# Centering moved from the rows of h to the rows of e, and the last eight tiles finished tile by tile, in a two-hop graph layer

**Trace summary.** How to read it: one execution, slowest core, us unless ns; L and a number is a source line. 1 busy time by engine, 2 the same in 40 slices (tenths; PEclk the granted TensorE clock), 3 DMA queues, 4 the chain that set the end, 5 groups by cost and what they waited for, 6 DMA issues and landing times.

```text
span 389.7 us, 12437 instructions
## 1 busy us (share of the span) xinstructions
PE 373.7 (96%) x5826; PEld 221.8 (57%) x5826; DVE 289.6 (74%) x339; ACT 60.0 (15%) x157; POOL 39.6 (10%) x50
## 2 busy tenths in 40 slices
PE   4997999999999999999999999999999999999992
PEld 4663456645654664466456536644664574467982
DVE  6999359965982989398569829883985799298546
ACT  5511300400040013004000400220040004002221
POOL 4746600000000000000000000000000000000055
PEclk9999999999999999999999999999999999999999
DMA  8999999995993899299759939992996699200012
GB/s 273 390 386 382 387 385 385 384 386 200 388 386 143 295 387 384 68 394 386 255 193 387 385 119 333 386 359 84 391 387 226 224 387 385 89 2 2 5 57 81
DMA packets 55603, 108.39 MB, mean 278 GB/s; under 512 B 2528, under 2 KB 3552, under 8 KB 55552
## 3 DMA queue, kind: packets, MB, share of 16 engines
q1 hardware_dynamic: 54976, 107.49, 75.6%
q10 hardware_dynamic: 448, 0.05, 0.1%
q0 software_dynamic: 128, 0.07, 0.1%
HBM read 106.29 MB, written 1.31 MB: 276 GB/s over the span
## 4 chain that ended last, share of the span: by engine, by line
PE 88%; SPq 6%; DMA 3%; DVE 1%; ACT 1%; issue 0%
PE v_sum L571 41%; PE h_sum L600 32%; PE h_sum L627 8%; SPq L194 5%; DMA work<-adj_dram 3%; PE h_sum L614 2%; PE v_sum L614 2%; PE v_flip L579 1%; SPq L191 1%; PE h_sum L671 1%; PE v_sum L671 1%; PE v_sum L627 0%; PE h_sum L697 0%; DVE fin L510 0%; DVE h_acc L474 0%
## 5 line engine op out<-in xcount | busy, mean ns | idle before, releaser
L407 DVE STREAM_TRANSPOSE work<-work 128x1024 f32<-128x1024 f32 x200 | 227.6, 1207 | 0.0
L571 PE MATMUL v_sum<-work,e 128*64 128x256 f32 x1600 | 178.8, 381 | 1.6 <-DMA work<-adj_dram 1.6
L571 PEld LDWEIGHTS v_sum<-work,e 128*64 128x64 f32 x1600 | 112.6, 137 | 67.1 <-issue 10.0
L600 PE MATMUL h_sum<-work,v_rep 32*64 32x512 f32 x2304 | 125.9, 589 | 0.6 <-ACT v_rep L340 0.6
L600 PEld LDWEIGHTS h_sum<-work,v_rep 32*64 32x64 f32 x2304 | 51.3, 132 | 70.5 <-issue 69.8
L421 DVE TENSOR_TENSOR h_acc<-h_sum,h_acc 128x512 f32<-128x512 f32 (+1 forms) x64 | 31.2, 550 | 72.1 <-PE h_sum L600 59.5
L332 ACT COPY v_t<-v_sum 128x256 f32<-128x256 f32 x10 | 3.7, 372 | 261.6 <-PE v_sum L571 261.6
L280 POOL TENSOR_TENSOR work<-work,gamma 128x512 f32<-128x512 f32 x4 | 5.1, 1270 | 330.5 <-DVE work L489 330.5
L627 PE MATMUL h_sum<-work,v_rep 32*64 32x256 f32 x1184 | 37.2, 377 | 0.0
L627 PEld LDWEIGHTS h_sum<-work,v_rep 32*64 32x64 f32 x1184 | 27.9, 131 | 7.0 <-issue 3.5
L346 ACT COPY v_rep<-v_flip 32x256 f32<-32x256 f32 x80 | 29.0, 363 | 1.2
(11 more groups left out here) (95 smaller groups left out, 136.1 us busy)
## 6 DMA issues: line engine op xcount, KB each, us to landing
work<-adj_dram SPq DMA_DIRECT2D x90, 1024.0 KB, 14.1
work<-adj_dram SPq DMA_DIRECT2D x20, 512.0 KB, 12.0
xr<-x_dram SPq DMA_DIRECT2D x5, 256.0 KB, 4.4
out_dram<-xr SPq DMA_DIRECT2D x8, 128.0 KB, 1.8
out_dram<-xr SPq DMA_DIRECT2D x1, 256.0 KB, 2.1
gamma<-L_gnn_ln_gamma_dram POOLq DMA_DIRECT2D x1, 32.0 KB, 5.0
beta<-L_gnn_ln_beta_dram POOLq DMA_DIRECT2D x1, 32.0 KB, 5.7
w_two<-L_gnn_W_u_dram ACTq DMA_DIRECT2D x1, 16.0 KB, 3.2
```

Source lines behind the costliest of these rows:

```text
L407: nc.vector.transpose(pair, pair).then_inc(pair_turned, 1)
L571: last = nc.tensor.matmul(v_sum[p % 2][D * h:D * h + D, 0:W // 2], e[:, t, :], work[:, p % 2, t, W // 2 * h:W // 2 * h + W // 2], start=t ...
L600: last = nc.tensor.matmul(h_sum[g][D * h:D * h + D, 0:WIDE * SQ].rearrange("d (b t r) -> d b t r", b=2, r=SQ), v_rep[SQ * g:SQ * g + SQ, s ...
```

**Old kernel.**

| what | value |
|---|---|
| time, median of 3 | 391.75 us (390.7 to 391.97) |
| profiled execution: its time, its span | 391.52 us, 389.7 us |
| granted TensorE clock | 0.998 |
| TensorE busy (matmul) | 373.7 us, 96% |
| VectorE busy | 289.6 us, 74% |
| ScalarE, GpSimd busy | 60.0 us, 39.6 us |
| chain of waits: TensorE's share | 88% |
| of it, sums of v, wide steps, narrow steps | 41%, 32%, 8% |

**Task.**

```python
h = jnp.maximum(_layernorm(x, axis=-1), 0.0)
# _L0_gnn_ref(ego_embeddings = h):
res = ego_embeddings
u = par_u[0] * par_u[1] * (diag_u[:, None] * ego_u @ W_u) + ego_u
i = par_i[0] * par_i[1] * (diag_i[:, None] * ego_i @ W_i) + ego_i
e = jnp.concatenate([u, i], axis=0)
h = adj @ (adj.T @ e)
mu = jnp.mean(h, axis=-1, keepdims=True)
var = jnp.var(h, axis=-1, keepdims=True)
out = (h - mu) * jax.lax.rsqrt(var + LN_EPS) * ln_gamma + ln_beta + res
# result: x + out
```

**Modification.** VectorE centers e over d, in five chunks of eight tiles, after it has turned the tiles of panel 0 and while TensorE works on the first wide step. TensorE waits for all five chunks ahead of the sums of panel 1. Panel 0 was summed with e as it was, so its v is centered in `flip_v(0)`, by a matmul with `center` in place of the turn. All that is summed into h is thus centered already: `center_group` becomes `flip_group`, which turns, and `center_fold` becomes `fold`, a one on the diagonal in place of 1 - 1/D and 0 in place of -1/D, its second half still multiplied by gamma. The last eight tiles are no longer scaled by halves and added at once, but tile by tile, in one operation that scales and adds, and their rows are stored in two halves. The semaphore `fin_centered` is renamed `fin_flipped`.

```diff
-            sp.wait_ge(last_ready, 1)
-            sp.dma_start(tiles_of(out_users, out_items, 2 * WIDE, NARROW), xr[:, 2 * WIDE:T, :]).then_inc(stored, 16)
-            sp.wait_ge(stored, 16 * (2 * TAIL + 1))
+            for half in range(2):
+                first = 2 * WIDE + NARROW // 2 * half
+                sp.wait_ge(last_ready, NARROW // 2 * half + NARROW // 2)
+                sp.dma_start(tiles_of(out_users, out_items, first, NARROW // 2),
+                             xr[:, first:first + NARROW // 2, :]).then_inc(stored, 16)
+            sp.wait_ge(stored, 16 * (2 * TAIL + 2))
...
-            nc.gpsimd.memset(center_fold[:, 0, :], -1.0 / D)
+            nc.gpsimd.memset(fold[:, 0, :], 0.0)
...
-            nc.gpsimd.affine_select(out=center_fold[:, 0, :], in_=center_fold[:, 0, :], compare_op=ALU.not_equal,
-                                    fill=1.0 - 1.0 / D, base=0, pattern=[[-1, D]], channel_multiplier=1)
+            nc.gpsimd.affine_select(out=fold[:, 0, :], in_=fold[:, 0, :], compare_op=ALU.not_equal,
+                                    fill=1.0, base=0, pattern=[[-1, D]], channel_multiplier=1)
...
-            nc.gpsimd.tensor_tensor(center_fold[:, 1, :], center_fold[:, 0, :], gamma[:], ALU.mult).then_inc(gamma_ready, 1)
+            nc.gpsimd.tensor_tensor(fold[:, 1, :], fold[:, 0, :], gamma[:], ALU.mult).then_inc(gamma_ready, 1)
...
+            def center_e(c):
+                nc.vector.tensor_reduce(total[:, chunk(c)], e[:, chunk(c), :], AX_X, ALU.add).then_inc(e_summed, 1)
+                dve.wait_ge(e_summed, c + 1)
+                nc.vector.scalar_tensor_tensor(e[:, chunk(c), :], over_d(total[:, chunk(c)]), -1.0 / D, e[:, chunk(c), :],
+                                               ALU.mult, ALU.add).then_inc(e_centered, 1)
...
             turn(0, 4, PAIRS)
+            for c in range(CHUNKS):
+                center_e(c)
 
             dve.wait_ge(xr_ready, CHUNKS)
...
-            def last_scale(half):
-                part = slice(NARROW // 2 * half, NARROW // 2 * half + NARROW // 2)
+            def last_rows(half):
                 dve.wait_ge(fin_rstd, TAIL + half + 1)
-                nc.vector.tensor_tensor(fin_z[:, TAIL, :].rearrange("p (b k d) -> p b k d", b=2, d=D)[:, half],
-                                        last_bank[half][:].rearrange("p (k a d) -> p k a d", a=2, d=D)[:, :, 1],
-                                        over_d(fin[:, 2, TAIL, part]), ALU.mult).then_inc(fin_scaled, 1)
+                for k in range(NARROW // 2):
+                    t = NARROW // 2 * half + k
+                    row = xr[:, 2 * WIDE + t, :]
+                    nc.vector.scalar_tensor_tensor(row, last_bank[half][:, P * k + D:P * k + P], fin[:, 2, TAIL, t:t + 1], row,
+                                                   ALU.mult, ALU.add).then_inc(last_ready, 1)
 
             last_sum(0)
             last_inverse(0)
             last_sum(1)
-            last_scale(0)
+            last_rows(0)
             last_inverse(1)
-            last_scale(1)
-            dve.wait_ge(fin_scaled, TAIL + 2)
-            nc.vector.tensor_tensor(xr[:, 2 * WIDE:T, :], xr[:, 2 * WIDE:T, :],
-                                    fin_z[:, TAIL, :].rearrange("p (a d) -> p a d", d=D),
-                                    ALU.add).then_inc(last_ready, 1)
+            last_rows(1)
...
             def flip_v(p):
                 pe.wait_ge(v_taken, p + 1)
+                if p == 0:
+                    pe.wait_ge(pool_step, 4)
                 for k in range(JB // 2):
-                    last = nc.tensor.transpose(v_flip[:, P * k:P * k + P], v_t[:, P * k:P * k + P], ident[:])
+                    part = slice(P * k, P * k + P)
+                    if p == 0:
+                        last = nc.tensor.matmul(v_flip[:, part], v_t[:, part], center[:], start=True, stop=True)
+                    else:
+                        last = nc.tensor.transpose(v_flip[:, part], v_t[:, part], ident[:])
                 last.then_inc(v_flipped, 1)
...
                 wide_step(p - 1)
+                if p == 1:
+                    pe.wait_ge(e_centered, CHUNKS)
                 add_pairs(p, ahead, PAIRS)
...
-            def center_group(m):
+            def flip_group(m):
                 for k in range(4):
-                    last = nc.tensor.matmul(fin_bank[m][:, P * k:P * k + P],
-                                            h_acc[:, 4 * m + k].rearrange("p g r -> p (g r)"), center[:],
-                                            start=True, stop=True)
-                last.then_inc(fin_centered, 1)
+                    last = nc.tensor.transpose(fin_bank[m][:, P * k:P * k + P],
+                                               h_acc[:, 4 * m + k].rearrange("p g r -> p (g r)"), ident[:])
+                last.then_inc(fin_flipped, 1)
...
-            center_group(0)
-            center_group(1)
+            flip_group(0)
+            flip_group(1)
...
-            center_group(2)
-            center_group(3)
+            flip_group(2)
+            flip_group(3)
...
-                                            center_fold[:].rearrange("p a d -> p (a d)"), start=True, stop=True)
-                last.then_inc(fin_centered, 1)
+                                            fold[:].rearrange("p a d -> p (a d)"), start=True, stop=True)
```

More of the change, by code:

```diff
@@ L65, in build @@
         center = sb("center", [P, P])
-        center_fold = sb("center_fold", [P, 2, D])
+        fold = sb("fold", [P, 2, D])
         w_two = sb("w_two", [P, 2, P])
@@ L134, in build @@
         e_ready = sem("e_ready")
+        e_summed = sem("e_summed")
+        e_centered = sem("e_centered")
         pair_added = sem("pair_added")
@@ L141, in build @@
         h_taken = sem("h_taken")
-        fin_centered = sem("fin_centered")
+        fin_flipped = sem("fin_flipped")
         fin_squared = sem("fin_squared")
@@ L241, in _ @@
             pool.wait_ge(pool_step, 3)
-            nc.gpsimd.affine_select(out=center_fold[:, 0, :], in_=center_fold[:, 0, :], compare_op=ALU.not_equal,
-                                    fill=1.0 - 1.0 / D, base=-D, pattern=[[-1, D]], channel_multiplier=1)
+            nc.gpsimd.affine_select(out=fold[:, 0, :], in_=fold[:, 0, :], compare_op=ALU.not_equal,
+                                    fill=1.0, base=-D, pattern=[[-1, D]], channel_multiplier=1)
             nc.gpsimd.affine_select(out=center[:], in_=center[:], compare_op=ALU.not_equal, fill=1.0 - 1.0 / D, base=0,
@@ L353, in fin_squares @@
             def fin_squares(m):
-                act.wait_ge(fin_centered, m + 1)
+                act.wait_ge(fin_flipped, m + 1)
                 nc.scalar.activation(fin_square[:, m, :], fin_bank[m][:], ACT.Square).then_inc(fin_squared, 1)
@@ L367, in _ @@
             for half in range(2):
-                act.wait_ge(fin_centered, TAIL + half + 1)
+                act.wait_ge(fin_flipped, TAIL + half + 1)
                 nc.scalar.activation(fin_square[:, TAIL, :].rearrange("p (b k d) -> p b k d", b=2, d=D)[:, half],
```

**Estimate beforehand.** TensorE was taken to bound the kernel (373.7 of 389.7 us busy), its order setting the end. Terms -1.75 + 0.1 + 0.25 = -1.4 us took 391.75 to 390.3 us, 8 times in 10 between 389.2 and 391.5.

**Outcome.** The kernel needs nearly the same time, 0.25% less.

| | before | after |
|---|---|---|
| time, median of 20 executions | 391.2 us | 390.39 us |
| ratio, 95% interval | | 0.9975 (0.9966 to 0.9984) |
| profiled execution: time, span | 391.52, 389.7 us | 389.8, 388.0 us |
| granted TensorE clock | 0.998 | 0.999 |
| TensorE, VectorE busy | 373.7, 289.6 us | 372.3, 296.5 us |

The change made the kernel faster by 0.25%, which is 0.98 us (0.0025 x 391.2), between 0.63 and 1.33 us. That ratio goes by the means of the executions, 391.34 and 390.36 us; the medians in the table differ by 0.81 us. The two profiled executions differ by 1.7 us, more than the medians do; single executions of one kernel lie up to 2.0 us apart (389.48 to 391.44 after), so the spans alone don't give the size of the gain.

The account below looks back on a forecast made before the run.

Parts of the forecast that it names:

- The turns: Wide part at the end: turning instead of centering by matmuls saves 1.0 us at the first pair, 0.75 after the second.
- ScalarE's squares: After the second pair: second square waits 0.30 us for matmuls, first comes only 0.5 us earlier; 0.75 us gain counted.
- The new end: Last eight tiles: VectorE gains little, one more store issue costs 0.4 us, half-sized store lands 0.3 sooner; +0.1 us counted.
- The first panel's turn: Turn of the first panel: two more passes on TensorE, +0.25 us.
- VectorE's centering: First wide step: five reductions and five centerings, 8.7 us, fit VectorE's 10.2 us of idling; TensorE should not wait.
- The rival of the forecast: Before panel 1: centering slowed beside GpSimd's additions outlasts the wide step by 3 us, giving 393.3 us; slower had 0.06.
- The likeliest case: Whole kernel: faster by over 0.3%, chance 0.61.
- the case that had 0.33: Whole kernel: time within 0.3% of before, chance 0.33.

**Why the prediction landed near the time, and where its gain fell short.**

The kernel became 0.98 us faster (391.34 to 390.36 us in the mean, 391.2 to 390.39 in the median; ratio 0.9975, 0.9966 to 0.9984), because the groups of tiles in the last panel are turned in one pass for each pair of tiles instead of being centered by matmuls in two. With the new end of the last eight tiles taken out again, all of the gain stayed (ratio 0.9975). With only the early additions, the kernel was 0.55 us slower (1.0014). From these two runs the shorter tail gives about 1.5 us, and the early part takes about a third of it back. No run has the turns at the end without the early part, so the 1.5 us rest on this difference and on the stretches of the traces below.

1. **The turns, forecast at 1.75 us, were right.** TensorE takes two groups of 8 tiles, a pair, at a time. A pair held it for 1.98 us before (367.74 to 369.72 and 376.81 to 378.79) and for 1.03 after (367.58 to 368.61). The first pair gave 0.95 us. After the second, the forecast let the path go on through ScalarE's squares and counted 0.75; from the start of that pair to the matmuls of the last eight tiles it was 5.18 us before (376.81 to 381.99) and 4.37 after (375.70 to 380.07), 0.81 less. Together 1.76. With the change's turns and the old end the same two stretches took 1.02 and 4.38 us. The forecast called the wide part 16 tiles; it is 32, two in each of the 16 matmuls, and the count of passes was right.

2. **The new end, forecast at 0.1 us of cost, cost a little more by the traces, and timing could not tell it from nothing.** The four operations of a half took 0.86 us, where 0.77 was assumed for them. Only the queue of stores matters: GpSimd finished the fourth group at 384.39, its two stores were issued at 384.42, and both halves of the last eight tiles, the second ready at 384.87, had to queue behind them. Two issues of some 0.45 us instead of one, against a landing 0.26 us sooner (388.0 - 385.74 = 2.26 us from last issue to end, for 389.7 - 387.18 = 2.52), leave about 0.2 us. With the new end alone the kernel measured 1.0007 of the time before (0.9994 to 1.0019).

3. **The first panel's turn, forecast at 0.25 us, took 0.28** (1.17 us for 0.89).

4. **VectorE's centering was free, as forecast.** It ended at 49.7 us, 2.9 us before the first wide sum came. Alone it measured 1.0007 (0.9997 to 1.0017), and every stretch of its trace from the first panel's turn to the sums of the last panel was as long as before. The rival of the forecast, GpSimd's additions beside it, did show: the first two centerings took 0.99 and 1.05 us while GpSimd still ran, the later ones 0.69. That is some 0.7 us out of the slack, of which 2.9 us were left, so TensorE did not wait. The Trainium skill (SBUF — State Buffer, Who interferes with whom) says that a VectorE instruction with two SBUF inputs contends with a GpSimd instruction that reads SBUF, and that a reduction never contends on this chip. The trace agrees: the reductions beside GpSimd took 0.64 to 0.67 us, the later ones 0.68.

5. **What was missed: a gap of TensorE that the longer stream of instructions brought.** The forecast took added passes to cost their own time and no more. Ahead of the turn of the eighth panel TensorE idled, so that the stretch from the copy of that panel's v to the spread of the turned v took 4.42 us in the changed kernel and 4.00 before. That stretch was longer by 0.12 to 0.42 us in all five kernels that have more TensorE matmuls than the kernel before in or ahead of the first turn, and in none of the three that have not, with one trace of each. With VectorE's centering and its wait alone it was 4.00; with the turn by matmuls alone 4.23; and with one unrelated small matmul more near the start, no other change, 4.12. So neither the centering nor its wait is needed for the gap, and it goes with where the instructions lie in TensorE's stream.

   The traces also show the place. In all five traces with the gap, 8,129 records of TensorE (weight loads, matmuls and waits, counted by their starts) lie ahead of the end of the idle time. The next one is the turn's first in the changed kernel, its second with the turn by matmuls alone, and its third with one small matmul more. In the three traces without the gap, that record lies behind the turn, in the sums of the ninth panel. In all eight traces it starts 2.38 to 2.50 us after the latest transfer of instructions before it began (286.77 after 284.39 in the changed kernel). The profile has 45 such transfers on one queue, 0.74 MB together, or 16 KB each, and TensorE runs 2 x 5812 instructions in the changed kernel, 258 for each transfer. A record that is the first of such a block, and waits for it to arrive, would fit all of this; no run moves the transfers by themselves, so this cause is argued and not shown. The Trainium skill (Runtime: NRT & Kernel Launch, Instruction fetch mechanics) says that instructions come in blocks of 16 KiB, 256 instructions, and that crossing a border is mostly hidden; the size agrees with the transfers of this trace, and the gap would be a place where the crossing is not hidden.

The sum from the traces is -1.76 + 0.2 + 0.28 + 0.42 = -0.86 us, and -0.98 (-1.33 to -0.63) was measured; the forecast was -1.4. In the two other kernels with all of the early part the gap was 0.29 and 0.30 us, and with these the sum is -0.98 to -0.99. The tail's own gaps, 0 to 0.43 us, differed between executions with the same TensorE instructions up to there (0.37 us in the kernel before, 0.01 with the new end alone) and are left out of the sum. Open is the rest of the 0.6 us that one more small matmul cost, of which its trace shows 0.12. The kernel with VectorE's centering alone, measured beside it and without a gap, had a median of 391.42 us for 391.66, so some 0.2 us separate the two, and the other 0.3 to 0.4 us may not belong to the matmul.

The forecast time, 390.3 us, lay 0.1 us from the measured 390.39, and that close it was by luck. It started from 391.75, the median of three executions, and the median of 20 was 391.2; the gain was smaller by nearly the same amount. The likeliest case, faster by over 0.3%, had been given 0.61, and the measured 0.25% lies in the case that had 0.33. The forecast gain of 1.4 us is outside the measured interval by a little.

**What to carry to other kernels.**

Work that is linear and repeated at the end of the critical engine can be done once on its input, by an engine that idles then: seven microseconds of VectorE cost nothing here, and one pass fewer for each pair of tiles came back almost in full (1.76 us; 16 passes of about 0.12 us are 1.9). What was added to the critical engine's stream cost more than its own time here (0.28 us and a gap of 0.29 to 0.42), so measure whether an addition opens a gap elsewhere, for instance with one instruction of the same kind more at the start, whose result nothing uses. Before splitting a last store, look at what holds its queue: an issue took 0.45 us here, more than the 0.26 us that the half-sized transfer gave back.

**What the runs showed of the hardware that was not expected.**

- One small TensorE matmul more near the start, in a stretch that waits for loads, went with a kernel of 391 us slower by 0.15% (0.06 to 0.24%), and with a gap of TensorE of 0.12 us at a place some 280 us later.
- The idle time ended at the same record of TensorE's stream, behind 8,129 others, in all five traces that had it, and 2.38 to 2.48 us after a transfer of instructions had begun.
- Gaps of TensorE of up to 0.43 us in the last panel differed between single executions: 0.37 us in the kernel before, 0.01 in a kernel with the same TensorE instructions up to there.
